# Attention rounds of two quarters, with K's block diagonal and K's transposition moved to DMA and the spread shared by three engines

**Trace summary.** How to read it: one execution, slowest core, us unless ns; L and a number is a source line. 1 busy time by engine, 2 the same in 40 slices (tenths; PEclk the granted TensorE clock), 3 DMA queues, 4 the chain that set the end, 5 groups by cost and what they waited for, 6 DMA issues and landing times.

```text
span 176.3 us, 4048 instructions; the slowest of 8 cores (174.0 to 176.3 us)
## 1 busy us (share of the span) xinstructions
PE 155.2 (88%) x1598; PEld 120.1 (68%) x1598; DVE 133.5 (76%) x251; ACT 111.4 (63%) x185; POOL 76.5 (43%) x82
## 2 busy tenths in 40 slices
PE   7939999999999889999989959978948963999993
PEld 5826886777777656767767647755736743788993
DVE  0068099758999999999969996999999689328432
ACT  2163499426569988798895797991888994025000
POOL 8160085910152327545370557672346596510000
PEclk9996999999999999999999987999996999699999
DMA  5899991710173004547035207601014614466322
GB/s 133 263 280 366 335 296 51 175 33 4 23 157 66 0 0 100 115 90 164 19 76 123 48 6 161 187 10 59 0 65 94 144 71 154 88 140 208 119 89 91
DMA packets 21139, 20.30 MB, mean 115 GB/s; under 512 B 2608, under 2 KB 15408, under 8 KB 21120
## 3 DMA queue, kind: packets, MB, share of 16 engines
q1 hardware_dynamic: 19936, 17.62, 36.5%
q0 software_dynamic: 1184, 2.43, 6.4%
HBM read 7.45 MB, written 4.19 MB: 66 GB/s over the span
## 4 chain that ended last, share of the span: by engine, by line
PE 37%; DVE 28%; SPq 9%; issue 8%; ACT 8%; DMA 7%; POOL 1%; DVEq 0%; ACTq 0%
PE ps_p L324 15%; PE ps_a L324 8%; DVE split L621 7%; DVE kd L677 5%; DMA ot<-in_k_w_t 4%; SPq L196 4%; PE ps_p L336 4%; ACT pt L512 4%; SPq L200 4%; DVE ex L701 4%; PE ps_a L336 3%; DVE mx L694 3%; DVE weights L726 3%; DVE pt L736 2%; DVE kt L662 2%
## 5 line engine op out<-in xcount | busy, mean ns | idle before, releaser
L828 POOL TENSOR_TENSOR weights<-ex,inv 128x512 f32<-128x512 f32 x16 | 20.2, 1260 | 57.1 <-DVE inv L718 57.1
L324 PE MATMUL ps_p<-split,wo 128*128 128x512 f32 (+1 forms) x168 | 39.6, 389 | 3.1 <-DVE split L621 2.4
L512 ACT ACTIVATE pt<-weights 32x512 f32<-32x512 f32 x60 | 37.5, 625 | 0.5
L324 PEld LDWEIGHTS ps_p<-split,wo 128*128 128x128 f32 x168 | 29.9, 203 | 10.4 <-issue 3.3
L324 PE MATMUL ps_p<-split,wk 128*128 128x512 f32 x120 | 30.2, 400 | 0.3 <-DVE split L621 0.3
L677 DVE COPY kd<-kt 32x512 f32<-32x512 f32 x64 | 27.1, 424 | 1.5
L377 PE MATMUL ps_a<-pt,vs 128*32 128x128 f32 x512 | 17.9, 281 | 9.9 <-issue 9.1
L324 PEld LDWEIGHTS ps_p<-split,wk 128*128 128x128 f32 x120 | 21.8, 188 | 7.0 <-issue 1.2
L377 PEld LDWEIGHTS ps_a<-pt,vs 128*32 128x32 f32 x512 | 13.6, 112 | 13.6 <-issue 13.3
L501 ACT ACTIVATE ex<-ex 128x512 f32<-128x512 f32 x16 | 10.1, 633 | 16.9 <-DVE ex L701 16.8
L351 PE MATMUL ps_s<-kd,kt 128*32 128x128 f32 x512 | 18.1, 284 | 0.8 <-DVE kd L677 0.5
(11 more groups left out here) (66 smaller groups left out, 223.4 us busy)
## 6 DMA issues: line engine op xcount, KB each, us to landing
xs<-in_x SPq DMA_DIRECT2D x3, 1024.0 KB, 17.2
out<-xs SPq DMA_DIRECT2D x12, 256.0 KB, 2.3
oc<-ot SPq DMA_DIRECT2D x45, 64.0 KB, 2.1
kt_in<-ks SPq DMA_DIRECT2D x22, 64.0 KB, 2.5
oc<-ot POOLq DMA_DIRECT2D x19, 64.0 KB, 2.6
ot<-in_k_w_t SPq DMA_DIRECT2D x4, 256.0 KB, 7.7
xs<-in_x SPq DMA_DIRECT2D x4, 256.0 KB, 7.8
oc<-in_o_w_t SPq DMA_DIRECT2D x1, 1024.0 KB, 14.4
```

Of the source, the lines that this page charges most:

```text
L324: last = nc.tensor.matmul(bank[:, p % 2, 0:t1 - t0], w[:, a, i, P * c:P * c + P], split[:, slot, d, i, t0:t1], start=(i == 0 and a == d), ...
L512: last = nc.scalar.activation(pt[rows, q % 2, :, :, 32 * pair:32 * pair + 32].rearrange("p g u f -> p u g f"), turned[rows, q % 2, :].rear ...
L828: nc.gpsimd.tensor_tensor(prob[:, r, :].rearrange("p (n j) -> p n j", j=H), ex[:, r, :].rearrange("p (n j) -> p n j", j=H), inv[:, r, :].u ...
```

**Timings so far.**

- time, median of 3 runs: 178.95 us
- the profiled execution's time: 178.12 us
- its span, slowest core: 176.3 us (cores 174.0 to 176.3)
- TensorE busy: 155.2 us, 88%
- VectorE busy: 133.5 us, 76%
- ScalarE busy: 111.4 us, 63%
- GpSimd busy: 76.5 us, 43%
- granted TensorE clock, slowest core, as a share of full speed: 0.96

**Computes.**

```python
def modulated_linear(x, s, aff_w, aff_b, w, b):
    style = s @ aff_w.T + aff_b
    w_mod = w[None, :, :] * style[:, None, :]
    demod = rsqrt(sum(w_mod * w_mod, axis=2) + 1e-8)
    return einsum('bni,boi->bno', x, w_mod * demod[:, :, None]) + b

# x: (32, 512, 512); 16 heads of 32
kx = modulated_linear(x, s, k_...).reshape(B, N, H, D)
q = k = v = kx
scores = einsum('bnhd,bnjd->bnhj', q, k) / sqrt(D)     # per token, head against head
A = softmax(scores, axis=-1)
out = einsum('bnhj,bnjd->bnhd', A, v).reshape(B, N, F)
out = modulated_linear(out, s, o_...)
return x + out
```

**Modification.**

- The loop goes by rounds of two quarters. In a round TensorE does both scores, both transpositions to V, one projection item, the products with V of the two quarters of the round in front, and a second projection item.
- From the third quarter on `kd` is filled by four DMAs for a round (SyncE) in place of eight copies by VectorE.
- K goes to a scratch tensor in HBM, an item at a time, and comes back regrouped by four DMAs for a batch in place of 16 from SBUF to SBUF. `ks` has two batches' room, `kt_in` one batch's in place of two.
- The spread is shared: two bands by ScalarE, one by VectorE, one by GpSimd. GpSimd adds the bias to all rows of x, and VectorE finishes all output items from PSUM; before, ScalarE and GpSimd did this for the first eight.
- K's eighth item is projected before the loop. The third batch's output is split in the last round.
- The last batch's output is halved by quarters (the first two, the last two) in place of by token groups, and a half is regrouped once its two quarters are done.

The core of the diff: the order of work of each engine, and the new DMAs.

```diff
-BIAS_AT = {2: (2, 0), 4: (2, 1), 6: (2, 2), 8: (2, 3), 10: (3, 0), 11: (3, 1), 12: (3, 2), 15: (3, 3)}
+WARM_UPS = 9
+
+ROUNDS = NQ // 2
+FIRST_FILL = 2 * C
+FILLS = [[FIRST_FILL + 2 * r, FIRST_FILL + 2 * r + 1] for r in range(ROUNDS)]
+
+SPLITS = {0: ("k", B - 1), 3: ("o", 0), 5: ("o", 1), 7: ("o", 2)}
...
+        def k_store(eng, b, c):
+            return eng.dma_start(k_scratch[b, c], ks[:, b % 2, c, :])
+
+        def kt_load(eng, b, g):
+            src = k_scratch[b].rearrange("c (h d) n -> d (c h) n", d=D)
+            return eng.dma_start(kt_in[32 * g:32 * g + 32, :, :], src[:, :, P * g:P * g + P])
+
+        def kd_dma(eng, r, g):
+            rows, k = slice(32 * g, 32 * g + 32), 2 * r % Q
+            return eng.dma_start(kd[rows, g, :, :].rearrange("p n f -> p (n f)"),
+                                 kt[rows, QT * k:QT * k + 2 * QT, :].rearrange("p t h -> p (t h)"))
...
+            def keep_k(b, c):
+
+                sp.wait_ge(s["proj_out"], C * b + c + 1)
+                k_store(sp, b, c).then_inc(k_stored[b], DMA)
+
             def regroup_k(b):
 
-                sp.wait_ge(s["proj_out"], C * b + C)
-                if b >= 2:
-                    sp.wait_ge(s["kt_ready"], Q * (b - 2) + Q)
-                for hh, g in KT_SP[b]:
-                    kt_dma(sp, b, hh, g).then_inc(kt_landed[b], DMA)
+                sp.wait_ge(k_stored[b], C * DMA)
+                if b > 0:
+                    sp.wait_ge(s["kt_ready"], Q * b)
+                for g in range(G):
+                    kt_load(sp, b, g).then_inc(kt_landed[b], DMA)
+
+            def diagonal(r):
+
+                sp.wait_ge(s["kt_ready"], 2 * r + 2)
+                sp.wait_ge(s["s_ps"], 2 * r)
+                for g in range(G):
+                    kd_dma(sp, r, g).then_inc(s["kd_landed"], DMA)
...
+                sp.wait_ge(s["o_out"], done)
+                sp.dma_start(out_v[b, c], xs[:, b, c, :]).then_inc(s["stored"], DMA)
 
             load()
-            for b in range(3):
-                regroup_k(b)
+            for c in range(C):
+                keep_k(0, c)
+            regroup_k(0)
+            for c in range(C):
+                keep_k(1, c)
+            diagonal(1)
+            regroup_k(1)
+            for c in range(3):
+                keep_k(2, c)
+            diagonal(2)
+            keep_k(2, 3)
+            regroup_k(2)
+            diagonal(3)
+            keep_k(3, 0)
+            keep_k(3, 1)
             regroup_out(0)
+            keep_k(3, 2)
+            diagonal(4)
+            keep_k(3, 3)
             regroup_k(3)
-            for b in range(1, B):
-                regroup_out(b)
-                for p in STORES[b]:
-                    store(p)
-            sp.wait_ge(s["stored"], (len(ITEMS) - FIRST_O) * DMA)
+            diagonal(5)
+            regroup_out(1)
+            store(0, 0)
+            diagonal(6)
+            for c in range(1, C):
+                store(0, c)
+            diagonal(7)
+            regroup_out(2)
+            for c in range(C):
+                store(1, c)
+            regroup_last(0)
+            regroup_last(1)
+            for b in range(2, B):
+                for c in range(C):
+                    store(b, c)
+            sp.wait_ge(s["stored"], B * C * DMA)
...
-            for q in range(NQ):
-                scores(q)
-                values(q)
-                if q in FILL_FIRST:
-                    projection(FILLS[q][0])
-                if q >= LAG:
-                    attention(q - LAG)
-                if q not in FILL_FIRST:
-                    for p in FILLS[q]:
-                        projection(p)
-
-            projection(AFTER - 1)
+            projection(C + 3)
+
+            for r in range(ROUNDS):
+                scores(2 * r)
+                scores(2 * r + 1)
+                values(2 * r)
+                values(2 * r + 1)
+                projection(FILLS[r][0])
+                if r > 0:
+                    attention(2 * r - 2)
+                    attention(2 * r - 1)
+                projection(FILLS[r][1])
+
             attention(NQ - 2)
             attention(NQ - 1)
...
-                for pair in range(4):
+                for pair in range(2):
                     rows = slice(32 * pair, 32 * pair + 32)
                     last = nc.scalar.activation(
                         pt[rows, q % 2, :, :, 32 * pair:32 * pair + 32].rearrange("p g u f -> p u g f"),
                         turned[rows, q % 2, :].rearrange("p (u g f) -> p u g f", u=OCT, g=G), ACT.Copy)
-                last.then_inc(s["pt_ready"], 1)
+                last.then_inc(s["pt_act"], 1)
...
+            for r in range(ROUNDS):
+                q0, q1 = 2 * r, 2 * r + 1
+                exps(q0)
+                values_out(q0)
+                exps(q1)
+                values_out(q1)
+                if r > 0 and FILLS[r - 1][1] < FIRST_O:
+                    project_out(FILLS[r - 1][1])
+                if r > 0:
+                    attention_out(q0 - 2)
+                spread(q0)
+                if r > 0:
+                    attention_out(q1 - 2)
+                if FILLS[r][0] < FIRST_O:
+                    project_out(FILLS[r][0])
+                spread(q1)
+                if r in SPLITS:
+                    kind, b = SPLITS[r]
                     for i in range(C):
-                        split_out(OUT_SPLITS[q], i)
-                if q in LATE_OUT:
-                    for p in O_ITEMS[q]:
-                        project_out(p)
-                if q in FILL_FIRST:
-                    attention_out(q - LAG)
-
-            project_out(AFTER - 2)
-            project_out(AFTER - 1)
-            for i in range(2):
-                split_out(B - 2, i)
+                        if kind == "k":
+                            split_x(b, i)
+                        else:
+                            split_out(b, i)
+
             attention_out(NQ - 2)
-            for i in range(2, C):
-                split_out(B - 2, i)
             attention_out(NQ - 1)
...
             heads_together(0)
-            diagonal(0, range(G))
+            first_diagonal(0)
+            heads_together(1)
+            first_diagonal(1)
             add_eps(1, ps_s[:, 0, :], "var_o_ps", "factors_o")
             inverse_root(1, "root_o", "factors_o")
-            heads_together(1)
-            diagonal(1, range(G))
-            for q in range(NQ):
-
-
-                ahead = q + 2 < NQ
-                if q - 1 in OUT_SPLITS:
+            heads_together(2)
+            heads_together(3)
+            for i in range(2, C):
+                weight_low(wo, wo_t, i, "wo_hi", "wo_lo")
+            for r in range(ROUNDS):
+                q0, q1 = 2 * r, 2 * r + 1
+                maxima(q0)
+                shift(q0)
+                maxima(q1)
+                shift(q1)
+                if r > 0 and FILLS[r - 1][1] >= FIRST_O:
+                    finish(FILLS[r - 1][1])
+                sums(q0)
+                inverses(q0)
+                mask_inverses(q0)
+                sums(q1)
+                inverses(q1)
+                mask_inverses(q1)
+                turn(q0)
+                spread(q0)
+                turn(q1)
+                spread(q1)
+                if FILLS[r][0] >= FIRST_O:
+                    finish(FILLS[r][0])
+                if r + 2 < ROUNDS:
+                    heads_together(q0 + 4)
+                    heads_together(q1 + 4)
+                if r in SPLITS:
                     for i in range(C):
-                        split_low("o", OUT_SPLITS[q - 1], i)
-                maxima(q)
-                if 0 < q < NQ - 1:
-                    diagonal(q + 1, (3,))
-                shift(q)
-                if q > 0:
-                    turn(q - 1)
-                for i in X_SPLITS.get(q, ()):
-                    split_low("k", B - 1, i)
-                if ahead:
-                    heads_together(q + 2)
-                sums(q)
-                if ahead:
-                    diagonal(q + 2, (0,))
-                inverses(q)
-                if ahead:
-                    diagonal(q + 2, (1,))
-                mask_inverses(q)
-                if ahead:
-                    diagonal(q + 2, (2,))
-
-            turn(NQ - 1)
-            spread_last()
-            for i in range(C):
-                split_low("o", B - 2, i)
-            for p in range(AFTER, LAST_O - 1):
+                        split_low(*SPLITS[r], i)
+
+            for p in (AFTER - 1, AFTER, AFTER + 1):
                 finish(p)
             for i in range(C):
-                split_low("o", B - 1, i, 0, HALF)
+                split_low("o", B - 1, i, 0)
+            for p in (AFTER + 2, AFTER + 3):
+                finish(p)
             for i in range(C):
-                split_low("o", B - 1, i, HALF, N)
-            for p in range(LAST_O - 1, len(ITEMS)):
+                split_low("o", B - 1, i, 1)
+            for p in range(LAST_O, len(ITEMS)):
...
```

(128 more changed lines are left out.)

247 lines of the change are left out of this document (84 added, 163 removed).

**Effect.** The changed kernel takes 215.0 us (median of 4 runs, 213.61 to 216.23) against 179.05 us: 1.20 times as long, interval 1.188 to 1.213. Ratios and their intervals leave out executions that ran slow at a lower granted clock on one die; times in us are medians of all executions. The span of the profiled execution goes from 176.3 to 213.1 us, on all cores alike (209.5 to 213.1). The cores' mean granted clock was 0.82 to 0.84 in the profiled execution and up to 0.90 in the other three, which took 213.6 to 216.2 us: that difference of the clock isn't what makes the loss.

A forecast was written before the change was run, and what follows sets the result against it. VectorE sets the main stretch's pace (98.8 of 107.4 us), TensorE close behind and alone in the tail. A stall-free loop ending near 136 us, waits for K and the output's split, and a 24 us tail plus store: 176.5 us, range 171 to 183.

The forecast's parts named there:

- Removed from VectorE: 23.7 us: Main stretch: 56 of 64 block diagonal copies at 424 ns leave VectorE; with work added it falls to some 90 us.
- With AV one round behind, nothing short should stop TensorE.: Loop: with the products with V a round later, TensorE should meet no short stalls; not all of it was expected.
- K through HBM: Rounds where batches 2 and 3 land: store then load, two to three us each; VectorE waits 2 to 4 us.
- Moves the first scores from 40 to about 43 us.: Before the loop: one more projection stands ahead of the first scores, moving them from 40 to about 43 us.
- The tail, 24 us of TensorE: After the loop: the opening split ends about 3 us earlier; the tail keeps 24 us of TensorE and its store.
- The sum: Loop: first scores at about 43 us and some 91 us for the rest; without stalls it would end near 136.
- The way to slower: Loop: round trips and regroupings line up, ScalarE holds up exponentials; three more stalls of 2 to 3 us make 183; slower 0.35.

**Why the prediction was wrong.**

**The main cause.** The forecast was 176.5 us, with at most 183, and the kernel took 215.0. The loss is program order. The change kept the arithmetic and put it into a looser arrangement, but placed three pieces of work in a list behind waits that had nothing to do with them. Put back one after the other, with the same instructions and DMAs, the ratio to the kernel before went 1.201, 1.115 (the diagonal's DMAs issued ahead of K's stores and loads and the output's regrouping), 1.094 (the output's demodulation factors made before the first quarters are regrouped), 1.017 (ScalarE's bank emptied ahead of the exponentials). That is 18 of the 20 points of loss. The middle step is small against its intervals (about 2 points), but it came out the same alone (1.201 to 1.180), and the first scores moved from 50.3 to 45.05 us with it. The largest on the direct evidence is the first: TensorE stood 28.1 us waiting for the block diagonal's DMA, all gone with the order changed alone, and the time fell from 215.0 to 200.1 us.

**"Removed from VectorE: 23.7 us" of diagonal copies.** Right in size: eight copies and 3.4 us were left of 64 and 27.1. VectorE was busy 98.8 us of the main stretch before and 84.9 us of it after (50.3 to 184.5 us), where I had forecast some 90 (3 us of the difference is work that now lies ahead of the first scores). It bought nothing, because VectorE ceased to be what TensorE waited for. With the copies given back to VectorE the kernel took 215.3 us, the same as without them, but it lost the time elsewhere: TensorE waited no more for the diagonal, and 32.9 us for banks of PSUM, which it writes and ScalarE and VectorE had not emptied. So that run doesn't price the copies. What shows that the DMAs are in time when they are issued in time is the kernel with nothing but the queue's order changed: no wait for the diagonal was left there.

**"With AV one round behind, nothing short should stop TensorE."** This is the step that failed. I checked what each step needs as data, and found a round of slack for the four diagonal DMAs (the last scores free `kd`, the source is ready a round before). I never priced them in the queue. In the four rounds that TensorE waited longest for they were issued 7 to 12 us after both had been given, behind K items that ScalarE had yet to empty, behind a batch's loads, and behind ten regroupings that take 0.6 us each to issue. I had named the queue "that also waits for other things", but only for K.

**K through HBM, "VectorE waits 2 to 4 us" when a batch must land.** The mechanism was right and too small by a factor of two: VectorE stood idle for K 24.5 us in four waits, 4.0 to 8.9 us each, one of them (6.2 us) for batch 0, 8.9 and 5.4 for batches 2 and 3. Store and load landed in 5.4 and 6.4 us at the start, not in 2 to 3 each; the page of before has such a figure for 256 KB stores alone (2.3 us), and none for a load that regroups. But going through HBM is not what costs. With K regrouped in SBUF by 16 DMAs, in the kernel with the first two orders put right, the time was 193.5 us against 194.7. Nor did the single `kt_in` hold the loads: in the changed kernel each was issued 8 to 16 us after VectorE had emptied it. What cost was the coupling: VectorE, held by K, was late with the shifts, ScalarE waited for them with a full bank behind them in its list, and TensorE waited 10.2 us for that bank. With the bank emptied first VectorE still waited 10.5 us for K, and the kernel took 184.1 us.

**"Moves the first scores from 40 to about 43 us."** They started at 50.3 us. TensorE finished its part at 38.8 us and then waited 6.7 us for the first of five instructions of VectorE of 0.2 us each, which stood behind the regrouping of batch 0, back from HBM at 40.4 us. With them ahead the scores started at 45.05 us and the kernel took 4.7 us less; of the 2 us that are left over the estimate 1.4 are TensorE's own work in front, which ended at 41.3 us in that trace and at 39.9 before, and 0.5 a wait for the first diagonal. VectorE didn't wait for batch 0's K there.

**The tail, 24 us of TensorE.** Nearly kept: 25.7 us (184.5 to 210.2), with a granted clock of 0.81 from 184.5 us to the end where the stretch of before had 0.94. The tail is no part of the loss: with its last stores it took 28.6 us, and 28.9 before.

**The sum.** 43 us for the first scores and 91 us of work make 134 us, not 136; against a miss of 38.5 us this decides nothing.

**The way to slower.** I had it as round trips and regroupings that line up and hold ScalarE, at 183 us. The holding of ScalarE was real and one of the three costs. Its price, three stalls of 2 to 3 us, left out that a wait also moves what stands behind it in every other list, and that TensorE works at half clock after it (the scores of a round took 3.6 us in place of 1.95).

**What stays open.** The last 1.7% of loss (0.7 to 2.7) with all three orders put right, and why the gain that was forecast doesn't come even then: TensorE there still waits 5.6 us for VectorE's splits, 5.1 us ahead of the first output item for something that the profile doesn't name, 3.1 us for VectorE's output items, 2.7 us for a bank of ScalarE's and 2.4 us for a diagonal. I didn't take these apart. The rounds of two quarters were never undone by themselves, so what they cost or give isn't known. That a DMA in a queue of its own would have done what the reordering did wasn't tried.

**What to carry to other kernels.**

Before moving work from an engine to a DMA, write down the whole list of the engine that issues it, and for each issue the time at which everything ahead of it can go: the slack of the data is no use if the issue stands behind a wait for something later. The same holds for what empties a buffer: put it ahead of anything that waits for a third engine, all the more when only two buffers turn over. And when one wait is removed and half of the gain appears, read who waits for whom again before doubting the theory: the waits here stood one behind the other, and while they did, VectorE's work could be taken away or given back without any effect on the time.

**What the runs showed of the hardware.**

- Waits cost TensorE twice. After holes of 3 to 9 us the granted clock fell to 0.5, its lower level of 1.2 GHz: the 64 matmuls of a round's scores took up to 3.6 us in place of 1.95, and 12 projection matmuls 4.4 to 5.5 in place of 3.0. The same 1,598 matmuls were busy 166.5 us in the changed kernel and 153.5 us with the three orders put right. The Trainium skill, "TensorE: Matmul & The Clock Gate", section "What's actually happening", states that a gate passes half of the 2.4 GHz pulses to an idle array; the trace agrees with the two levels.
- Not all of these 13 us come from holes. From 151 us on the changed kernel's profiled execution, on all eight cores, was granted 0.81 even where TensorE worked without a break, between the two levels, and 12 projection matmuls took 3.4 us there in place of 3.0. In the tail of the kernel with the three orders put right the granted clock was 0.94. What set this wasn't looked for.
- A DMA of the diagonal (128 KB in SBUF) landed in 2.3 to 2.5 us when nothing was in flight, and in 6.3 and 6.8 us when issued right behind the four loads of a batch. The loads themselves (256 KB each, rows of 512 bytes) took 3.4 to 7.1 us.
- GpSimd's copy of one band of the spread took 759 ns on average, and VectorE's of the same size 0.42 us in most places and 0.69 to 0.70 in others, the longer ones where ScalarE's copies began at the same moment. Which of the two neighbours slows it wasn't separated.
